# Graph attention: ring of six edge pieces, four mask buffers, finishing steps one per mask

### What does this kernel compute?

```python
x = x + gat(layernorm(x), adj, W, a)
# gat:
Wh = einsum('nf,hfo->hno', x, W); s1 = Wh.a1; s2 = Wh.a2          # 4 heads of 64
e = leaky_relu(s1[:, :, None] + s2[:, None, :], 0.2)
att = softmax(where(adj > 0, e, -9e15), axis=-1)
h_prime = einsum('hij,hjo->hio', att, Wh)
```

### What does the change do?

The edges are held in a ring of six pieces in place of two whole chunks of four; pos and neg have four buffers, `above` three. Of the four pieces of a chunk VectorE now cleans one and ScalarE three (before: two and two), two of these in the first head of the chunk that uses them. The scales e1 and f1 are interleaved in one tile, so that one product of twice the width scales both sums. The residual x is loaded into `out` itself, after the store of the chunk before has ended; mean and sum are added to it by fused scalar_tensor_tensor operations, one per 128 rows (eight per head). The steps of the finishing are placed before and after each neg.

```diff
-            act.activation(keep.e1[:], u[:], ACT.Exp).then_inc(exps_done, 1)
-            act.activation(keep.f1[:], u2[:], ACT.Exp).then_inc(exps_done, 1)
+            act.activation(keep.ef[:, :, :, 0], u[:], ACT.Exp).then_inc(exps_done, 1)
+            act.activation(keep.ef[:, :, :, 1], u2[:], ACT.Exp).then_inc(exps_done, 1)
...
-    PIECES_ADJ = 4
-    JP = NT // PIECES_ADJ
-    CLEAN_AT = {2: 2, 5: 3}
-    TAIL_AT = {1: (0,), 2: (1,), 3: (2, 3), 4: (4, 5), 5: (6, 7, 8), 6: (9, 10), 7: (11,)}
+    PIECES = 4
+    RING = 6
+    JP = NT // PIECES
+    QP = QH // PIECES
+    ABOVES = 3
+    MASKS = 4
+    DVE_CLEANS = {(2, 2): 0}
+    ACT_CLEANS = {(2, 4): 1, (4, 1): 2, (4, 3): 3}
+    COUNTED = 14
+    TAIL_AT = {(3, 0): (0,), (3, 1): (1,), (4, 0): (2,), (4, 1): (3,), (5, 0): (4,), (5, 1): (5,), (6, 0): (6, 7, 8), (6, 1): (9, 10),
+               (7, 0): (11, 12), (7, 1): (13, 14)}
...
-        edge = [m.sb(f"ga_edge{b}", [P, NT, CH], BF16) for b in range(2)]
+        edge = [m.sb(f"ga_edge{b}", [P, JP, CH], BF16) for b in range(RING)]
...
-        above = [m.sb(f"ga_above{b}", [P, QUAD, CH], BF16) for b in range(2)]
-        pos = m.sb("ga_pos", [P, 2, QUAD, CH], BF16)
-        neg = m.sb("ga_neg", [P, 2, QUAD, CH], BF16)
+        above = [m.sb(f"ga_above{b}", [P, QUAD, CH], BF16) for b in range(ABOVES)]
+        pos = m.sb("ga_pos", [P, MASKS, QUAD, CH], BF16)
+        neg = m.sb("ga_neg", [P, MASKS, QUAD, CH], BF16)
...
-        xr = m.sb("ga_xr", [P, TPC, C])
-        te = m.sb("ga_te", [P, TPC, DA])
-        tf = m.sb("ga_tf", [P, TPC, DA])
+        te = m.sb("ga_te", [P, TPC, 2, DA])
...
-        adj_in = [[m.sem(f"ga_adj_in{b}_{q}") for q in range(PIECES_ADJ)] for b in range(2)]
-        edge_ready = [[m.sem(f"ga_edge_ready{b}_{q}") for q in range(PIECES_ADJ)] for b in range(2)]
+        adj_in = [m.sem(f"ga_adj_in{b}") for b in range(RING)]
+        edge_ready = [m.sem(f"ga_edge_ready{b}") for b in range(RING)]
...
-            for c in range(NC):
-                for q in range(PIECES_ADJ):
-                    if c >= 2:
-                        pool.wait_ge(neg_done, ((c - 2) * H + H - 1) * QH + (q + 1) * (QH // PIECES_ADJ))
-                    pool.dma_start(edge[c % 2][:, q * JP:(q + 1) * JP, :], io["adj"][c, :, q * JP:(q + 1) * JP, :]).then_inc(adj_in[c % 2][q], 16)
+            for p in range(NC * PIECES):
+                c, q = p // PIECES, p % PIECES
+                if p >= RING:
+                    last_user = (p - RING) // PIECES * H * QH + (H - 1) * QH + ((p - RING) % PIECES + 1) * QP
+                    pool.wait_ge(neg_done, last_user)
+                pool.dma_start(edge[p % RING][:], io["adj"][c, :, q * JP:(q + 1) * JP, :]).then_inc(adj_in[p % RING], 16)
...
-                sp.dma_start(xr[:], io["x"][c * CH:(c + 1) * CH, :].rearrange("(t p) f -> p t f", p=P)).then_inc(x_in, 16)
+                sp.dma_start(out[:], io["x"][c * CH:(c + 1) * CH, :].rearrange("(t p) f -> p t f", p=P)).then_inc(x_in, 16)
...
-                sp.wait_ge(steps, (c + 1) * H * 11)
+                sp.wait_ge(steps, (c + 1) * H * COUNTED)
...
+                sp.wait_ge(stored, 16 * (c + 1))
...
-            sp.wait_ge(stored, 16 * NC)
...
-                                                     mask[:, n % 2, j, it * P:(it + 1) * P], g[:, jt * H + h, :],
+                                                     mask[:, n % MASKS, j, it * P:(it + 1) * P], g[:, jt * H + h, :],
...
+            def clean(p):
+                act.wait_ge(adj_in[p % RING], 16 * (p // RING + 1))
+                act.activation(edge[p % RING][:], edge[p % RING][:], ACT.Relu).then_inc(edge_ready[p % RING], 1)
...
-                    if h == 2 and n in CLEAN_AT and c + 1 < NC:
-                        q = CLEAN_AT[n]
-                        act.wait_ge(adj_in[(c + 1) % 2][q], 16 * ((c + 1) // 2 + 1))
-                        piece = edge[(c + 1) % 2][:, q * JP:(q + 1) * JP, :]
-                        act.activation(piece, piece, ACT.Relu).then_inc(edge_ready[(c + 1) % 2][q], 1)
-                    if quad >= 2:
-                        act.wait_ge(pos_done, quad - 1)
+                    if (h, n) in ACT_CLEANS and c + 1 < NC:
+                        clean((c + 1) * PIECES + ACT_CLEANS[h, n])
+                    if c > 0 and (h + H, n) in ACT_CLEANS:
+                        clean(c * PIECES + ACT_CLEANS[h + H, n])
+                    if quad >= ABOVES:
+                        act.wait_ge(pos_done, quad - ABOVES + 1)
...
-                        last = act.activation(above[quad % 2][:, j, :], s1b[:, h, :], ACT.Relu, bias=keep.s2[:, QUAD * n + j, h:h + 1])
+                        last = act.activation(above[quad % ABOVES][:, j, :], s1b[:, h, :], ACT.Relu, bias=keep.s2[:, QUAD * n + j, h:h + 1])
...
+                before = g * COUNTED
+                if k < 2:
+                    dve.wait_ge(neg_used, (g + 1) * QH)
+                    if g > 0:
+                        dve.wait_ge(steps, before)
+                    ins = dve.tensor_reduce(te[:, :, k, :], sum_of(k), AX.X, ALU.add)
+                elif k == 2:
+                    dve.wait_ge(steps, before + 1)
...
+                    ins = dve.tensor_tensor(te[:], te[:], spread(keep.ef[:, c * TPC:(c + 1) * TPC, h, :], 3, DA), ALU.mult)
+                elif k < 7:
+                    dve.wait_ge(steps, before + k - 1)
+                    if k == 3:
+                        ins = dve.tensor_tensor(te[:, :, 0, :], te[:, :, 0, :], te[:, :, 1, :], ALU.add)
+                    elif k == 4:
+                        ins = dve.tensor_scalar(lone[:], te[:, :, 0, D:DA], 0.0, None, ALU.is_equal)
+                    elif k == 5:
+                        ins = dve.tensor_tensor(den[:], te[:, :, 0, D:DA], lone[:], ALU.add)
+                    else:
+                        ins = dve.reciprocal(den[:], den[:])
+                elif k < 7 + TPC:
+                    it = k - 7
+                    dve.wait_ge(steps, before + 4)
...
+                    ins = dve.scalar_tensor_tensor(out[:, it, cols], keep.mean[:, cols], lone[:, it, :], out[:, it, cols], ALU.mult, ALU.add)
+                else:
+                    it = k - 7 - TPC
+                    dve.wait_ge(steps, before + 6 + TPC)
+                    ins = dve.scalar_tensor_tensor(out[:, it, cols], te[:, it, 0, 0:D], den[:, it, :], out[:, it, cols], ALU.mult, ALU.add)
...
+            def piece_of(quad):
+                return quad // (H * QH) * PIECES + quad % QH // QP
...
-                n = quad % QH
-                return flat(edge[quad // (H * QH) % 2][:, QUAD * n:QUAD * (n + 1), :])
-            def clean(c, q):
-                dve.wait_ge(adj_in[c % 2][q], 16 * (c // 2 + 1))
-                piece = flat(edge[c % 2][:, q * JP:(q + 1) * JP, :])
-                dve.tensor_scalar(piece, piece, 0.0, None, ALU.max).then_inc(edge_ready[c % 2][q], 1)
+                at = quad % QP * QUAD
+                return flat(edge[piece_of(quad) % RING][:, at:at + QUAD, :])
+            def clean(p):
+                dve.wait_ge(adj_in[p % RING], 16 * (p // RING + 1))
+                piece = flat(edge[p % RING][:])
+                dve.tensor_scalar(piece, piece, 0.0, None, ALU.max).then_inc(edge_ready[p % RING], 1)
...
-                c, n = quad // (H * QH), quad % QH
+                p = piece_of(quad)
...
+                if quad < QH and quad % QP == 0:
+                    clean(p)
...
-                    q = n * QUAD // JP
-                    if c == 0 and n * QUAD % JP == 0:
-                        clean(0, q)
-                    dve.wait_ge(edge_ready[c % 2][q], c // 2 + 1)
-                if quad >= 2:
-                    dve.wait_ge(pos_used, quad - 1)
-                    dve.wait_ge(neg_done, quad - 1)
-                dve.tensor_tensor(flat(pos[:, quad % 2]), flat(above[quad % 2][:]), edges(quad), ALU.logical_and).then_inc(pos_done, 1)
+                    dve.wait_ge(edge_ready[p % RING], p // RING + 1)
+                if quad >= MASKS:
+                    dve.wait_ge(pos_used, quad - MASKS + 1)
+                    dve.wait_ge(neg_done, quad - MASKS + 1)
+                dve.tensor_tensor(flat(pos[:, quad % MASKS]), flat(above[quad % ABOVES][:]), edges(quad), ALU.logical_and).then_inc(pos_done, 1)
...
-                if quad >= 2:
-                    dve.wait_ge(neg_used, quad - 1)
-                dve.tensor_tensor(flat(neg[:, quad % 2]), flat(pos[:, quad % 2]), edges(quad), ALU.logical_xor).then_inc(neg_done, 1)
+                if quad >= MASKS:
+                    dve.wait_ge(neg_used, quad - MASKS + 1)
+                dve.tensor_tensor(flat(neg[:, quad % MASKS]), flat(pos[:, quad % MASKS]), edges(quad), ALU.logical_xor).then_inc(neg_done, 1)
+            def tails_at(g, n, half):
+                if g > 0:
+                    for k in TAIL_AT.get((n, half), ()):
+                        tail(g - 1, k)
...
+                tails_at(g, n, 0)
...
```

(21 more changed lines are left out.)

### What does the profiler show before the change?

The page is one execution under the profiler, slowest core; times in us unless marked ns, Lnnn a source line. Parts: engine busy times, 40 slices in busy tenths (PEclk is TensorE's granted clock), DMA queues, the critical chain, the costliest instruction groups (busy, mean ns, idle before and its releaser), DMA issues. The chain is left out here.

```text
span 2767.5 us, 46768 instructions
## 1 busy us (share of the span) xinstructions
PE 2321.0 (84%) x17690; PEld 1942.5 (70%) x17690; DVE 2148.7 (78%) x3423; ACT 1881.6 (68%) x3296; POOL 450.3 (16%) x462
## 2 busy tenths in 40 slices
PE   5608898898998992969999999999976079999997
PEld 3407888888888881746666666666655079999997
DVE  3288898998998996858899988888846257777775
ACT  1258798888888871237788888888856157766775
POOL 0160000000000000000000000000003654455553
PEclk9959999999999995979999999999987589999999
DMA  2015322421421003774021221222121486666663
GB/s 70 1 24 129 77 58 52 88 52 47 86 52 49 24 2 110 193 197 118 21 84 73 79 79 40 79 79 79 57 70 63 144 212 209 202 199 206 212 213 98
DMA packets 109815, 271.73 MB, mean 98 GB/s; under 512 B 27732, under 2 KB 72660, under 8 KB 97812
## 3 DMA queue, kind: packets, MB, share of 16 engines
q0 software_dynamic: 33072, 153.41, 20.3%
q1 hardware_dynamic: 76520, 115.27, 13.7%
HBM read 218.66 MB, written 83.67 MB: 109 GB/s over the span
## 5 line engine op out<-in xcount | busy, mean ns | idle before, releaser
L494 ACT ACTIVATE ga_above<-ga_s1b,s 128x512 bf16<-128x512 f32 x1024 | 651.0, 710 | 133.5 <-DVE ga_pos L569 126.6
L474 PE MATMUL ga_acc<-ge,ga_pos 128*128 128x195 bf16 x4096 | 397.7, 251 | 114.4 <-DVE ga_pos L569 90.9
L1139 DVE TENSOR_REDUCE sa_mx<-sa_ps_n 128x1 f32<-128x512 f32 (+2 forms) x576 | 369.1, 645 | 106.1 <-PE sa_ps_n L1022 59.6
L474 PE MATMUL ga_acc<-gf,ga_neg 128*128 128x195 bf16 x4096 | 395.2, 249 | 58.0 <-DVE ga_neg L575 55.0
L474 PEld LDWEIGHTS ga_acc<-ge,ga_pos 128*128 128x128 bf16 x4096 | 356.3, 98 | 117.5 <-DVE ga_pos L569 91.3
L474 PEld LDWEIGHTS ga_acc<-gf,ga_neg 128*128 128x128 bf16 x4096 | 340.0, 98 | 102.9 <-DVE ga_neg L575 101.4
L1123 ACT ACTIVATE sa_ps_s<-sa_ps_s 128x512 f32<-128x512 f32 (+1 forms) x576 | 316.3, 549 | 117.6 <-PE sa_ps_s L1043 94.1
L1162 DVE TENSOR_TENSOR sa_pl<-sa_ps_s,sa_ph 128x512 fp32r<-128x512 f32 (+1 forms) x576 | 364.8, 636 | 10.6 <-ACT sa_ph L1131 9.8
L569 DVE TENSOR_TENSOR ga_pos<-ga_above,ga_edge 128x2048 bf16<-128x2048 bf16 x256 | 312.1, 1220 | 60.0 <-PE ga_acc L474 45.0
L1131 ACT ACTIVATE sa_ph<-sa_ps_s 128x512 fp32r<-128x512 f32 (+1 forms) x576 | 323.7, 562 | 16.9
L575 DVE TENSOR_TENSOR ga_neg<-ga_pos,ga_edge 128x2048 bf16<-128x2048 bf16 x256 | 311.8, 1218 | 0.0
(11 more groups left out here) (308 smaller groups left out, 4762.6 us busy)
## 6 DMA issues: line engine op xcount, KB each, us to landing
sorted_rows<-sa_zeros SPq DMA_DIRECT2D x16, 2120.0 KB, 7.6
ga_edge<-adj POOLq DMA_DIRECT2D x32, 1024.0 KB, 9.0
ga_s1b<-s_rows SPq DMA_DIRECT2D x32, 256.0 KB, 4.0
sa_qa<-q_high SPq DMA_DIRECT2D x64, 128.0 KB, 3.3
va<-pq_va SPq DMA_DIRECT2D x16, 260.0 KB, 5.5
gp_x<-x SPq DMA_DIRECT2D x4, 1024.0 KB, 9.8
ga_xr<-x SPq DMA_DIRECT2D x8, 512.0 KB, 4.9
out<-ga_out SPq DMA_DIRECT2D x8, 512.0 KB, 3.2
```

The lines of the kernel that those rows point to most:

```text
L474: last = pe.matmul(acc[h % 2][:, it * 512 + r * GW:it * 512 + (r + 1) * GW], mask[:, n % 2, j, it * P:(it + 1) * P], g[:, jt * H + h, :], ...
L494: last = act.activation(above[quad % 2][:, j, :], s1b[:, h, :], ACT.Relu, bias=keep.s2[:, QUAD * n + j, h:h + 1])
L1139: dve.tensor_reduce(mx[n % 2][:, it, kc:kc + 1], ps_n[f % 2][:, 0:cols], AX.X, ALU.max).then_inc(part_max[f % 2], 1)
```

### How fast was the old version?

| | |
|---|---|
| median of 3 runs | 2765.64 us (2762.19 to 2767.22) |
| profiled execution | 2769.31 us, span 2767.5 us |
| graph attention | from about 212 us (first mask) to 1042 us (last store issued) |
| all masks pos / neg on VectorE | 256 x 1220 ns / 256 x 1218 ns |
| TensorE matmuls of the stage | 8192, 128x195 each |
| granted TensorE clock in the stage | 0.96 to 1.00 |
| TensorE at the turn of its loop, 525.59 us | idle 2.78 us |

### Did it help?

The edit saved 2.6% of the run time.

The changed kernel takes 2693.17 us, median of 4 runs (2692.61 to 2693.99), against 2765.51 us before; the ratio is 0.9739, 95% interval 0.9722 to 0.9756. That is 72 us less. The profiled execution has a span of 2691.6 us (before 2767.5). The last mask of the attention stage starts at 959.3 us in place of 1032.5, while the first one starts 0.8 us later: the stage is 74 us shorter in this pair of executions, which differ by 76 us, so nearly the whole gain lies in it. (The profiled execution of before took 2769.3 us, 4 us more than its median; that is why the pair differs by more than the 72 us of the medians.)

The account below looks back on a forecast made before the run. No engine was taken to fill the attention period; VectorE was closest, losing time to waits. Seven chunks at 7.5 us plus 3 us for the first gave 55 us: 2765.6 to 2710.6 us, 8 times in 10 between 2694 and 2738.

Parts of the forecast that it names:

- The main cause: Attention stage: no engine fills the period of about 103 us; VectorE loses 7 to 10 us, mostly waiting for mask buffers and ScalarE.
- With three engines near 90 us and finite buffers I expect a period near 95.5 us: Attention stage: period per chunk near 95.5 us, not 90.5; 7.5 us less in each of seven chunks.
- VectorE's work per chunk falls to about 90.5 us: Attention stage: one cleaning of 1.22 us and 1.6 us of finishing less per chunk leave VectorE about 90.5 us.
- 0.4 us less per head: Finishing of a head on VectorE: 12 operations become 15, yet take 0.4 us less, 1.6 us per chunk.
- the sum that the forecast lists as new: Finishing of a head: one sum, counted among the operations replacing six of about 0.42 us.
- The first chunk gains perhaps 3 us: Start of the attention stage: the first chunk, which waits for its transfers, gains perhaps 3 us.
- The strongest way to the other side: Chunk start: two ScalarE cleanings of 3.60 us in one head make VectorE wait 7 us twice; about 2775 us; slower 0.03.

### Why the prediction missed its range

The time was forecast as 2711 us, 55 us less than before, within 2694 to 2738 us. It is 2693.2 us, 72 us less. The direction and the main mechanism were right. The gain per chunk and that of the first chunk were put too small, and the range ended 0.8 us above the result.

**The main cause**, that no engine filled the period of 103.7 us and that VectorE lost 8.1 us of each in waits which buffers can take: right. With all buffers of the change and one cleaning moved to ScalarE, but the old finishing (the steps that turn the sums of a head into output) at its old places, VectorE waited 1.2 us per chunk and the kernel took 2707.4 us: 57 of the 72 us. The ring and four masks alone, on the kernel before, gave 2734.1 us (31 to 34 us); the third buffer of `above` with the moved cleaning gave about 27 us more. How these 27 us divide between the two was not measured. The two steps nearly add up: at the old places of the finishing, going back from four masks to two costs 33 us, as much as four masks bring alone. Only with the finishing steps at their new places, before and after each mask, does it cost 67 us. Going back to two buffers of `above` in the changed kernel costs 36 us.

**"With three engines near 90 us and finite buffers I expect a period near 95.5 us"**: this is the step that failed. The forecast gave the coupling of the three engines (what they lose by waiting for one another) 5 us per chunk on top of 90.5 us of work of VectorE; no row stood behind the 5 us. The coupling costs 1.84 us, one wait for ScalarE. The turn of TensorE's loop (a pause of 2.7 us) is swallowed whole: VectorE makes masks on during it, and with four buffers it never waits for TensorE. The period is 93.82 us, so the gain is 9.84 us per period and not 7.5. The difference of 2.3 us is the sum of three errors: the coupling was 3.2 us too high, the work 1.5 us too low (next point), and the period before was taken as 103 us where it is 103.66. So the first two partly cancelled, and the forecast is nearer to the result than its steps deserve. Behind the first chunk's work the stage is 67 us shorter and not 52.5, which is 14 of the 17 us by which the sum fell short.

**"VectorE's work per chunk falls to about 90.5 us"**: too low, it is 92.0 us. The busy time of a stretch of 101 us (92.6 to 93.9 us) was taken for the work of a whole period of 103.7 us; over five whole periods VectorE was busy 94.8 us in each, and the period less its waits is 95.5 us. The fall of 3.5 us per chunk was a little more than forecast (1.2 for the cleaning and 1.6 for the finishing, 2.8 us).

**"0.4 us less per head"** from a cheaper finishing: about right in size and wrong in its reason, which is luck. A head without cleaning and wait takes 23.16 us with the old finishing, 23.06 us with the new operations at the old places and 22.65 us in the changed kernel. So the cheaper operations are worth 0.1 us and the new places 0.4 us, because there fewer steps wait for the step just in front. The count of the operations was also off by one: the sum that the forecast lists as new was there before. In the time of the kernel the operations and the places came out as 7 us each, with runs that scatter by 2 to 4 us; by the intervals of the heads the operations are worth about 3 us.

**"The first chunk gains perhaps 3 us"**: the first edge issue of the stage's course comes 75.1 us after the first mask in place of 82.2 us, 7 us less. That is another 4 us; the terms are read from one pair of executions and add up to 1 us more than the difference of the medians.

**The strongest way to the other side**, that two cleanings of 3.60 us in the first head of a chunk make VectorE wait 7 us twice per chunk: the mechanism is there, and it is the one wait that is left, but it takes 1.8 us once. With two buffers of `above` in the changed kernel the waits for ScalarE were 6.6 us per chunk and the time 2729.7 us; so the third buffer kept this price down. Even then the kernel was not slower than before.

**TensorE's clock** plays no part: the granted clock in the stage is 0.98 before and 0.99 after, which is its level of 2.4 GHz both times.

### What carries over to other kernels?

Where no engine fills the period, add up each engine's work over whole periods (a stretch of 101 us for a period of 103.7 us hid 1 to 2 us here) and compare it with the period. What is missing on the fullest engine is the most that deeper buffers between the stages can give: 8.1 us of waits per chunk here, of which they gave back 6.3. Look at each link of the line: here four masks brought 31 to 34 us, and a third `above` with one cleaning moved brought about 27 us more. Look also for memory that can be freed for it: a ring of six pieces in place of eight, and the residual loaded into the output tile, made room for four more mask tiles and one more `above`. Deepen the buffers before you put other work between a producer's outputs: the same places of the finishing steps cost 26 us with two masks and gained 7 us with four.

### What did the runs show of the hardware?

In the pairs read here, an operation of VectorE lets the next one start 0.07 to 0.09 us before its own recorded end, but only if that does not wait for its result. If it does, it starts 0.03 to 0.04 us after the recorded end. A sum of 128x260 recorded with 0.41 to 0.42 us was followed, counted from its start, after 0.34 us by an independent mask and after 0.45 us by an operation that read it. An operation on 128x4 (0.15 us) was followed after 0.19 us by one that read it, and a reciprocal on 128x4 (0.18 us) after 0.09 us by one that did not. Spreading the chain of small steps among independent operations took 0.4 us off each head of 23.06 us, about 1.6 us of VectorE's work per chunk, with no operation removed. The Trainium skill, on its page Perfetto Trace Analysis in the section Optimizing Scalar/DVE Operations, says that the write-acknowledgement part of an instruction's recorded latency overlaps with the next instruction; by that rule, the trace agrees for the independent successor. The Trainium skill, on its page VectorE: DVE Perf Modes in the section The DRAIN you can't avoid, says that in a row of copies a semaphore after each costs nothing extra over one after the last. No run here takes a semaphore out, so this stays untested here: what costs 0.11 us is a next operation that waits for the one just in front.

Eight fused operations on 128x64 took as long as the four of 128x256 that they replaced: four of them in a row are recorded with 0.84 us, and two with 0.44 to 0.48 us. To the start of what follows, the four pairs of a head take 1.55 us in the changed kernel, and the four old operations (0.42 us each) take 1.48 us in the kernel with the old finishing. What was saved is the product of twice the width, 0.62 us to the next start, against 0.80 us for two products.
